# Two layers of post-norm attention and feed-forward: separate buffers for an item's two norms, independent MLP halves, and a new order of work

### What does this kernel compute?

```python
x = L0_attn_x                                             # (8, 256, 128)
x = _layernorm(x + _L0_attn_ref(x, ...))                  # latent attention, causal
x = _layernorm(x + _L0_ffn_ref(x, wg, W, b))              # 8 experts, top 1, capacity 256
x = _layernorm(x + _L1_attn_ref(x, Wq, bq, ...))          # attention, causal
h = relu(einsum('bsd,fd->bsf', x, quantize(W1)) + b1)     # d_ff = 512
x = _layernorm(x + einsum('bsf,df->bsd', h, quantize(W2)) + b2)
```

### What does the change do?

The statistics (`stats`, `mv`, `ve`, `rstd`, `nmean`, `shift`) get a plane and a semaphore for each of an item's two norms, and `x1`, the first norm's result, gets two planes, one for even and one for odd items. In layer 1 the second norm reads `acc`, where the sum is now made in place, and `y` belongs to the first norm alone. In the MLP, F 6 no longer waits for the evacuation of F 5, and F 7 runs over the quarters `c` outermost and waits for the evacuation of F 6 only ahead of quarter 2. The unread products go from 57 + 46 to 43 + 17, and the order strings of all five engines are new; of these the end of PE's is shown.

```diff
-EARLY, LATE = 57, 46
+EARLY, LATE = 43, 17
...
     "PE": """
...
-        pvmogogmfeefmgeemtpgfeemomeemmfeommeeoemmtgogfmmfgmmgfevetfemeemeoememoemmegmemegtommgoteegeeffeefoe
-        efoeeeeogogkfkkfgkkkkkgkkkkkkkkfkkkkkkkkfkkkkkkkkkkkgkkkkgkgkkkkkkg
+        ftfvgemmgemgmeemoeftmegememofmmoeeomemeftfvgemmgemgmmeeoeftmegememofeeoeoteeeggfeeofgeeofgeeofoffkkf
+        kkkgfkkkkgkkkkkgkkggggkg
...
-        stats = sb("stats", [128, NT, 6])
+        stats = sb("stats", [128, 2, NT, 6])
...
-        x1 = sb("x1", [128, NT, C])
+        x1 = sb("x1", [128, 2, NT, C])
...
             def power(it, which):
-                pool.wait_ge(var_ready, 2 * it.n + which + 1)
-                g.tensor_tensor(rstd[:, :], ve[:, :], neghalf[:, :], ALU.pow).then_inc(rstd_pow, 1)
+                pool.wait_ge(var_ready[which], it.n + 1)
+                g.tensor_tensor(rstd[:, which, :], ve[:, which, :], neghalf[:, :], ALU.pow).then_inc(rstd_pow[which], 1)
...
             def last_bias(it):
                 pool.wait_ge(x1_ready, it.n + 1)
+                until(pool, xo_ready, it.n)
...
             def normalise(it, which):
-                act.wait_ge(rstd_done, 2 * it.n + which + 1)
-                src = y if which == 0 or it.layer else acc
+                act.wait_ge(rstd_done[which], it.n + 1)
                 if which == 0:
-                    dst, signal = x1, x1_ready
+                    src, dst, signal = y, x1[:, it.par, :, :], x1_ready
+                    until(act, xo_ready, it.n - 1)
                 else:
-                    dst, signal = xo[:, it.par, :, :], xo_ready
+                    src, dst, signal = acc, xo[:, it.par, :, :], xo_ready
...
             def f_product(it, k):
-                if k in (2, 3, 5) or (k == 8 or it.layer and k == 6):
+                if k in (2, 3, 5) or (k == 8 and it.layer == 0):
                     gone(pe, "F", it, k - 1)
...
                 if k == 7 and it.layer:
                     gone(pe, "F", it, 5)
-                    gone(pe, "F", it, 6)
...
-            def mlp(k, dst):
+            def mlp(it, k, dst):
...
-                    for n in range(NT):
-                        for c in range(NF):
+                    for c in range(NF):
+                        if c == 2:
+                            gone(pe, "F", it, 6)
+                        for n in range(NT):
                             last = mm(dst[:, n * C:(n + 1) * C], hT[:, c, n * TILE:(n + 1) * TILE], w2T[:, c, :],
-                                      start=(c == 0), stop=(c == NF - 1))
+                                      start=(c == 0 and n == 0), stop=(c == NF - 1 and n == NT - 1))
...
             def f_step(it, k):
...
                 elif k == 3:
                     ready(dve, "F", it, k)
-                    until(dve, xo_ready, it.n)
+                    until(dve, x1_ready, it.n)
...
-                    v.tensor_tensor(y[:, :, :].rearrange("p n c -> p (n c)"), src[:, 0:T],
-                                    acc[:, :, :].rearrange("p n c -> p (n c)"), ALU.add).then_inc(taken[b], 1)
+                    both = acc[:, :, :].rearrange("p n c -> p (n c)")
+                    v.tensor_tensor(both, src[:, 0:T], both, ALU.add).then_inc(taken[b], 1)
                     gone(dve, "F", it, 7)
-                    statistics(y)
+                    statistics(acc, 1)
```

More of the change, by code:

```diff
@@ L160 @@
     "PE": """
[L161 to L165, removed]
@@ L166 @@
-        mfmfpemveeemmeepmgmeemgteeogmmegopggteeggeooegeeommeffeemmfoefemveeommpmmgogtmfmpfgmmeegfteemmepemfo
-        meevpeoeemmepmogmmgtommgmmpgfetevmfeemmefempemmfeoeemoetpemogvmgopgmmeegteemffpeemmmoeemmfemefmeeomt
-        pvmogogmfeefmgeemtpgfeemomeemmfeommeeoemmtgogfmmfgmmgfevetfemeemeoememoemmegmemegtommgoteegeeffeefoe
-        efoeeeeogogkfkkfgkkkkkgkkkkkkkkfkkkkkkkkfkkkkkkkkkkkgkkkkgkgkkkkkkg
+        paaavaaappppkkkkkkwkzkkwkkkzzkkkzkkkzkzpzpvzzkkwpkmzmmkkkzmmkkzmkkkzmmptmmkkkkzmkkkkmkkkekkeeteweepm
@@ new lines @@
+        meeommoeempmeeptvoopwffmeepfeemmfpweeopmmgomgpmmggggtmmggmgweepememmemeomtmpmoveeftfpeefwfepeomemepm
+        meegmogemepgogwtggpgmgomeegwmffeepfemmefmomommmgtmgpmpgeegvggteepgegwgemmeepeommepmweeopmmpfftmomfof
+        wpeemmmemepgemteogwgmegepggmmgeegoevgmmepoffmmpfomtfpwmeepeemgmeemgtommgpgoggmwggeepfefevgmemepofmmf
+        pomptmmgmgmtmgmgeeggmevgeegmpemegteepmemopoememememffeemmfoftmeoemvompmgmeegpmmeegogetepggvgogfmmfgm
+        emepeofmmpfteeevmopeepgoeegmmeffmemomtommgpmgfmpggmegegemeegtfemmoommeeffemmeegtoegmmgmmeefmgetmemeo
@@ L170 @@
+        fvemomepmemeotmemgemeopgfmpmfegememfgtveemmopfemmeoepememotegpveggmmgfmemepfmemeoptofememfmmoeeomeme
+        ftfvgemmgemgmeemoeftmegememofmmoeeomemeftfvgemmgemgmmeeoeftmegememofeeoeoteeeggfeeofgeeofgeeofoffkkf
+        kkkgfkkkkgkkkkkgkkggggkg
     """,
     "DVE": """
-        aaaaappapzazpwkzwzkzzzzpzpzmwzmmkmzpmmmmmhzmzpmwkmmhmmpmmmmhmmpmmmkhpwffpwfmkmpmmgcimmmmhiiiiffmmpik
-        mwpfmhpmgwckimmpiimmiimphikmffmmpmfmmphwgkciwipiiimmpimmmmpmmhkffpmwfmmkmphwgcmimmmpiimiimhmkpimmmmm
@@ L174 @@
-        hpffkwfwgmpicmmimimiimfpmfhmikmwpfmmmhpwgckimmpiiimimmpimfmfhmmfmmmmhmgpmimmciipiimmhimmmpmmmhffmmpm
-        fmmmhmmmgcimpmhiiiipimmffmmfmmmhmmfmmfpmmhgmmpmmfmhmmpmmmmhmmpgfmfmmmhmfmmmmppmhmgmmfmmfmmhmfmmpmmfh
-        fmmpgmmmmfhmmmmffmmhmmgmmfmmhmmmmmmhgfffffgfg
+        aaaaappapzapkzwzwzkzzzzpzwmzmmzmmzmphmmzmmkmmzhpwmmpmmmmhkppffmwpmfkmpwmmmghkicmmiimiimmpiwmmhmmpmmm
+        phkffpfwmmkmmpmgmcihpiiwiimkmpimffwmmfmmhmmpmmgmickhpiiiipwkimmpmmmpwmmhkffmpmfwmmpmmhmpkgcimwiiimim
+        pkimmffhmmpmfpmwmmhmgpickmmiimpiiwffkimmhpmfpmmmmhmgmicmmiimiimphmipmmmmmmffhmmfmmmhpmmgpcimmiiiifmf
@@ L177 @@
+        mhimmpmmfmpgmmhcmmpmffmimphmiimiimmimmfhmmfmmfmmhmmmgmmfmmhmmmmpmhpfmmfmmgmmhfpmmmpmmmhgmmfpmmfpmmfh
+        mmmmffmmhmmmmgmmfhmmmmffmmhmmmmgmmfhffgffffgg
     """,
     "ACT": """
-        paaaavpppwpkwkppvpwpkptwpkpeeeeetepoeeeeteekpwtoeepfweeekepeveneepgoeegpogtkwfpyeepntegeepwkgepegeoe
-        eepetkovpyefeeeepenwgtpokgwgpeveeeeppkeyoptwfppkeeeneewgtegpgpeekeeoeetpoveyetkwfeepewneegeevopgeeeg
-        potkfwpyeepneewgteekgpgposeeeeepesoyftnvpgtpegeeegseeepvesoeeeeptpyoptsfsepveeeneegeetgpeegeosteeeps
@@ L182 @@
-        eoeeeeefyoeeevengpotgpgesetefepeesyeepevoeenepgtgogpssteeveeefyeeeeeponeetgpgsvpgoeseeeteyepeefeeeet
-        onpgsvogeegeetpfseeeeyeoeeentgoggefetveeyeeeeoneegeetggtoeeeeeeyfeeoeeeengoggfyngggy
+        paaaavppppwkwkppvwptpkeeteeweepeeoeepeketpovpweepfkeepweenpgokpggtweeeyepetepoketevpfeeweepkeenpgeeo
+        eegpgtwpkoeeweyefeepontgpkgpgeeteevpewkeeepyeepweepokptfowpeeneeptgkeegwgeepeeoevkepypfotpweeneegpet
+        ekggpoweekeevpeepfyspostngtggeeevpeepeestepseeyeeoeefeeteoevpnpgseepgesegeeovtpeepeofsyteepespneegve
@@ L184 @@
+        oegeeptsopgfseeeeeteoyeeeneegteggefeteeeoyvepeneetoepgesepgsegeeftveepopyeesepensegevetggopeepyseetp
+        feseoeeoneetvgegegeeefteeeoyeeoneetvgegegeeefteeeoeyeeteneegogeegeefoeeoynfggnggggyy
     """,
     "POOL": """
-        mmmdmdmmdmmdrccccccmmccccdccmccmdcccncrccccmccmdymcnrmcdccccmcccccmcdymcccccnrcmdmcccccmdycmmdnccccr
-        mccmmdccccccymdcccccnrcccccccmmdymcnrmccdcccsccccccsynrccccsccccscccycssnccccccrcccccccsscccycccccnc
-        ccbsrcccyccscccnccccbrsscycccccccnccrbccsscccycccccccnccrsccccbscyccccncccbryccccccnccccrcbccccycccc
@@ L189 @@
-        crnccccbynby
+        mmmdmdmmdmcrcccccmccdccccmmdccmccnmccdrmyccccmccdmccmccdnccccrmccccmdmccyccccnmrdmccccmcdcycmcccmdcc
+        mnrmccdcmcccccmcccdcymnmccrccdmccmdcccccycsnsrcccccccscyscccccccccncrscccsccccycscccnscrccccccsscccc
+        ccyncccrccbccccyccnccrbccccscsccccyccnscccsccrcbyccscccscnccrbcccccccccycnccrbcccccccccyccncccrcbccc
+        ccccynrbnyby
     """,
     "SP": """
-        fxfxkqkqqxkmfxqkmmkqmxqkfmkqmsfqkmksfxxmqqksmkxqkmfqkmmkqxqfmkqssfmqkxqqkmskmxfqkqsmkmxqmkxqmkqskqmk
@@ L193 @@
-        xfmfqskqmkmxqkfmsqkmkfsqmkqmqkqmkffmmsmssss
+        xxffkqqkxqmkmfqxkmqkxqfkmmqkmsxqkfmqksqmfxkmqksqxkmqfmkqkxsmqfmkxqksqmkmqkmqskqmkxfxfqmkxsmqkxqmkfmq
+        ksmqkmxfqkmsqkmfqkmkqssfmkqmfqkmqkmfsmsmsss
     """,
@@ L352, in build @@
         y = sb("y", [128, NT, C])
-        stats = sb("stats", [128, NT, 6])
[L354 to L358, removed]
-        x1 = sb("x1", [128, NT, C])
+        stats = sb("stats", [128, 2, NT, 6])
+        mv = sb("mv", [128, 2, NT, 2])
+        ve = sb("ve", [128, 2, NT])
+        rstd = sb("rstd", [128, 2, NT])
+        nmean = sb("nmean", [128, 2, NT])
+        shift = sb("shift", [128, 2, NT])
+        x1 = sb("x1", [128, 2, NT, C])
         x1T = sb("x1T", [128, T])
@@ L414, in build @@
         f_dve = sem("f_dve")
-        var_ready = sem("var_ready")
+        var_ready = [sem(f"var_ready{w}") for w in range(2)]
         onehot_ready = sem("onehot_ready")
@@ L424, in build @@
         xr_done = sem("xr_done")
-        rstd_pow = sem("rstd_pow")
-        rstd_done = sem("rstd_done")
+        rstd_pow = [sem(f"rstd_pow{w}") for w in range(2)]
+        rstd_done = [sem(f"rstd_done{w}") for w in range(2)]
```

(42 more changed lines are left out.)

### What does the profiler show before the change?

The page is one execution under the profiler, slowest core; times in us unless marked ns, Lnnn a source line. Parts: engine busy times, 40 slices in busy tenths (PEclk is TensorE's granted clock), DMA queues, the critical chain, the costliest instruction groups (busy, mean ns, idle before and its releaser), DMA issues.

```text
span 461.8 us, 10543 instructions
## 1 busy us (share of the span) xinstructions
PE 423.5 (92%) x3688; PEld 291.9 (63%) x3688; DVE 303.6 (66%) x824; ACT 274.7 (59%) x599; POOL 213.1 (46%) x359
## 2 busy tenths in 40 slices
PE   3989999989999999999989899999999989999884
PEld 3546655656675765755756576676777767677552
DVE  3477766685768687865785868856676646675221
ACT  4534367825857557478185455846768656667622
POOL 1724245814746546455263242553647434545420
PEclk9989999979999999999999999999999979999998
DMA  5956442404512517125056222222322222221000
GB/s 157 158 108 89 87 97 65 109 2 71 99 32 61 107 39 136 44 51 89 16 111 98 57 60 57 53 61 61 83 60 57 69 66 48 51 52 34 13 13 12
DMA packets 52473, 31.60 MB, mean 68 GB/s; under 512 B 6539, under 2 KB 52118, under 8 KB 52374
## 3 DMA queue, kind: packets, MB, share of 16 engines
q1 hardware_dynamic: 52134, 30.93, 32.5%
q10 hardware_dynamic: 288, 0.01, 0.0%
HBM read 6.40 MB, written 2.10 MB: 18 GB/s over the span
## 4 chain that ended last, share of the span: by engine, by line
PE 52%; DVE 7%; SPq 6%; ACT 4%; issue 3%; DMA 2%; POOL 1%; ACTq 0%; POOLq 0%; DVEq 0%
SPq L515 6%; PE ps L1012 5%; PE ps L1089 5%; PE ps L992 4%; PE ps L963 4%; PE ps L1099 3%; PE ps L901 3%; PE ps L1095 2%; PE ps L997 2%; PE ps L1015 2%; PE ps L957 2%; DVE nm L1300 2%; PE ps L965 2%; PE ps L959 2%; DMA QS<-mT 2%
## 5 line engine op out<-in xcount | busy, mean ns | idle before, releaser
L738 ACT ACTIVATE prob<-ps 128x512 f32<-128x512 f32 x192 | 107.9, 595 | 33.8 <-PE ps L992 25.1
L603 POOL TENSOR_SCALAR_AFFINE_SELECT prob<-prob 128x256 f32<-128x256 f32 (+1 forms) x192 | 90.9, 489 | 68.8 <-ACT prob L738 67.0
L1300 DVE TENSOR_REDUCE nm<-ps 128x2 f32<-128x512 f32 x128 | 85.8, 685 | 28.6 <-PE ps L965 27.9
L963 PE MATMUL ps<-KS,QS 96*128 96x256 bf16 (+1 forms) x256 | 49.6, 277 | 4.4 <-DVE nm L1300 1.6
L992 PE MATMUL ps<-QS,KS 112*128 112x256 bf16 (+1 forms) x256 | 46.4, 278 | 4.8 <-DMA QS<-mT 2.3
L608 POOL TENSOR_TENSOR rstd<-ve,neghalf 128x2 f32<-128x2 f32 x32 | 23.1, 723 | 59.0 <-DVE nmean L1318 59.0
L1296 DVE TENSOR_REDUCE nm<-ps 128x4 f32<-128x512 f32 x64 | 43.8, 684 | 7.1 <-PE ps L959 6.3
L1012 PE MATMUL ps<-prob,vaug 128*32 128x256 f32 x512 | 41.3, 390 | 0.6 <-POOL prob L603 0.5
L965 PE MATMUL ps<-maskb,identb 128*128 128x256 bf16 x128 | 35.4, 277 | 0.0
L590 POOL TENSOR_TENSOR ks<-tb,cst 128x512 f32<-128x512 f32 x16 | 20.3, 1270 | 32.3 <-ACT tb L694 32.2
L901 PE MATMUL ps<-xT,WL 128*128 128x256 f32 x128 | 33.7, 387 | 0.7 <-DVE kc L1266 0.3
(11 more groups left out here) (210 smaller groups left out, 884.6 us busy)
## 6 DMA issues: line engine op xcount, KB each, us to landing
KS<-parts SPq DMA_DIRECT2D x48, 128.0 KB
QS<-parts SPq DMA_DIRECT2D x48, 128.0 KB
QS<-parts SPq DMA_DIRECT2D x96, 32.0 KB
KS<-parts SPq DMA_DIRECT2D x96, 32.0 KB
QS<-mT SPq DMA_DIRECT2D x32, 64.0 KB, 2.5
xin<-x SPq DMA_DIRECT2D x8, 128.0 KB, 2.7
xf<-x SPq DMA_DIRECT2D x8, 128.0 KB, 3.1
x_scratch<-xo SPq DMA_DIRECT2D x8, 128.0 KB, 2.5
```

The costliest lines, as they stand in the source:

```text
L603: g.affine_select(out=v, in_=v, compare_op=ALU.is_ge, fill=0.0, base=0, pattern=[[0, heads], [1, TILE]], channel_multiplier=-1).then_inc(c ...
L738: a_.activation(prob[:, (12 * it.n + k) % NP, :], ps[:, S2[k % 2], :], ACT.Exp).then_inc(taken[S2[k % 2]], 1)
L963: mm(dst[:, j * T:(j + 1) * T], head(QS, it, h, rows, slice(TILE, T)), head(KS, it, h, rows, slice(0, T)), start=(j == 0), stop=False)
L1300: v.tensor_reduce(nm[:, it.par, 1, h:h + 2], ps[:, b, :].rearrange("p (h t) -> p h t", h=2), AX.X, ALU.max, negate=True).then_inc(taken[b], 1)
```

### How fast was the old version?

| what | value |
|---|---|
| time, median of 3 runs | 462.18 us (459.41 to 463.95) |
| profiled execution, time and span | 463.39 us, span 461.8 us |
| mean granted clock of TensorE, share of full speed | 0.979 |
| PE busy | 423.5 us (92%), 3688 matmuls |
| DVE, ACT, POOL busy | 303.6 us (66%), 274.7 us (59%), 213.1 us (46%) |
| unread products (L926) | 103, busy 28.0 us |
| chain that ended last, largest shares | PE 52%, DVE 7%, SP queue 6% |

### What did the forecast say?

TensorE was taken to bound the kernel, busy 423.5 of 461.8 us, with a dependent chain deciding the end. Gains of 4.0 + 2.5 + 1.5 + 2.0 = 10 us off 462.2 gave 452 us, range 444 to 460.

### Did it help?

New time over old: 1.011, so slower.

The changed kernel takes 465.97 us (median of 6 runs) beside 460.8 us for the kernel before on the same chip; the ratio is 1.011, with a 95% interval of 1.007 to 1.015. It is slower by about 1%. The profiled execution took 466.88 us, its span is 465.3 us and the mean granted clock 0.960.

The account below looks back on a forecast made before the run.

Parts of the forecast that it names:

- The end: After the last item's attention: its chain of dependent steps gets shorter, 4.0 us by order plus 2.5 us by MLP halves.
- The wait of the last item's transpose: In the end, between divided attention rows and the transpose reading them: 4.0 of 4.8 us won by the new order.
- The MLP halves: In the last item's MLP: second evacuation directly follows the first, half the last product behind it; gain 2.5 us.
- The start: At the kernel's start: 14 fewer unread products, at most 3.0 us, taken as 1.5 since many fill waits.
- The body: In the body: separate statistics buffers and freed MLP halves win about 2 us net, the least certain term.
- The strongest way to the other side: New order costs 16 items 0.8 us waiting each (12.8), one low-clock stretch 3.4: about 472 us; slower by over 1% 0.08.

### Why was the prediction wrong?

The prediction was 452 us; the kernel takes 466 us. The body, which here is all up to the start of the last product of probabilities and values, grew by 9.5 us (433.44 to 442.90 us), and the end became 6.0 us shorter. The main cause is TensorE's clock: the new order leaves more and longer gaps in TensorE's work in the body, behind them the granted clock falls to 1.2 GHz, and the kernel spends 34.1 us of the body there instead of 17.1. That costs about 7 of the 9.5 us. It was shown by filling the gaps: with 97 unread products put where TensorE waited, the waits staying as they were, the kernel took 454.0 us, the low time fell from 34.1 to 3.4 us, and the jobs of the four stretches that had been low took 12.3 us less, while the rest from 60 us on took 1.4 us more. With 35 products ahead of the four low stretches alone it took 454.0 us too, on another chip, where the kernel before took 461.9 us. The new code is not to blame: with the order and the unread products of before and all of the new buffers and semaphores it took 458.5 us, 0.994 of the kernel before.

The clocks of the single executions point the same way. In the runs compared the kernel before ran at a mean granted clock of 0.978 to 0.996, the changed one at 0.958 to 0.969, and the one with 97 products in the gaps at 0.992 to 0.996. The clock is not all that makes executions differ: the kernel before took 461.1 and 461.8 us in its two with the highest clocks, 0.993 and 0.996, no less than in most others.

Point by point:

- **The end, a gain of 6.5 us: right, 6.0 us.** The wait of the last item's transpose, 4.8 us before, of which 4.0 were forecast as a gain, is gone. The timeline of the changed kernel shows it 0.06 us behind its operand:

```profile
445.95 0.29 DVE L1330 TENSOR_TENSOR on<-ps,rden 128x128 f32<-128x128 f32 x1
...
446.30 0.44 PE L1050 MATMUL ps<-cst,on 128*128 128x128 f32 x2 [0.30 <-DVE on L1330]
...
456.88 2.02 PE L1102 MATMUL ps<-w2T,hT 128*128 128x128 f32 x16 [0.16 <-ACT hT L782]
```

- **The MLP halves, a gain of 2.5 us: the size was right as far as the last product, 2.3 us, but the split is less than half of it.** From the start of the transpose of the first norm to the end of the last product it was 448.55 to 455.87 us, 7.3 us; now it is 453.88 to 458.90 us, 5.0 us. With the new code under the order and the unread products of before it was 445.21 to 451.54 us, 6.3 us: the split alone brought 1.0 us. There six unread products stand ahead of the last product (448.30 to 449.59 us); the other 1.3 us came with the new order, which has fewer of them. That the sum came out is in part luck. Two things went back in the changed kernel, which the chain of waits shows (start, duration, what):

```profile
451.82 0.43 PE ps L928 x2
452.25 1.78 PE ps L1102 x16
454.04 0.23 PE ps L1057 x2
...
454.73 1.14 PE ps L1096 x4
...
457.60 0.77 ACT xo L763 x2
...
458.50 0.73 POOL acc L622
...
459.33 0.43 DVE acc L1347
```

  The transpose of the last item's norm (L1057) stands behind the previous item's second MLP product (L1102), 2.2 us after its operand was ready at 451.66 us. And the sum with the bias (L622) now shares `acc` with the previous item's second norm (L763), and ends 0.3 us after the last product.

- **The start, a gain of 1.5 us for 14 products fewer: none is seen.** An estimate: if every weight load but those of the unread products counts with the usual step to the next, the kernel before has 40 of its 298 us behind it at 70.0 us and the changed one at 70.8 us. The start was not changed by itself in any run, so that the products had only filled waits is likely but not shown.

- **The body, a gain of 2 us: this is the step that failed.** The prediction took the body as TensorE's work plus its idle time, at the clock of before, and let separate buffers win from the idle time. The clock did not stay: low time went from 17.1 to 34.1 us, for about 7 us. And without the clock's part the body did not gain either, but grew by some 2.5 to 3 us (an estimate from the same jobs at the low and at the full clock), although 14 products are missing at its start.

- **The strongest way to the other side**, a new wait of 0.8 us in each of 16 items and one more low stretch, named both dangers and weighed them the wrong way round: 12.8 us for the waits and 3.4 us for the clock. What is not the clock came to 2.5 to 3 us; 17.1 us more at the low clock cost about 7. With its 3.4 us for one stretch, the prediction was near the price (2.5 and 3.0 us for two stretches of 6.8 us) and had the wrong number of them, and it put slower by over 1% at 8 in 100. A clock that had fallen twice past the start of the body before, at gaps of 0.6 and 1.7 us, was a reason to ask first what a new order does to the gaps.

The Trainium skill, page "TensorE: Matmul & The Clock Gate", section "HAM oscillation — how this bites in real kernels", counts the extra time of such stretches as half of the time spent at the low level. The traces show less: the same jobs took 12.3 us more in 30.7 us of low time, 0.40 of it, and from 0.36 to 0.47 in the single stretches. The same page, section "A second HAM failure mode: psum-queue depth-cycling", tells of frequent small idle times between groups of matmuls that let the clock swing; the stretch at 90.5 us, among four gaps of about half a microsecond, resembles it, though here the waits were for VectorE and ScalarE and the clock fell once.

### What carries over to other kernels?

Where TensorE sets the pace, a wait can cost more than its own length: behind it the clock can fall, and the work that follows took 1.6 to 1.9 times as long here. So compare orders of work by the gaps that they leave on TensorE and by the granted clock of each stretch, and only then by the waits removed. Here products that nobody reads paid in the gaps of the body, in a bank that was free there, and cost time on the chain of the last item. The gain in the end was real and stands alone: with the end's order changed and the body's left as it was the kernel took 454.7 us, 6.4 us less than before.

### What did the runs show of the hardware?

The granted clock fell behind gaps of 1.9 us, and in the midst of four of about half a microsecond (87.3 to 90.6 us; TensorE was busy for 1.0 of the 2.4 us from 88.0 on). The stretch at 254.3 us began some 2 us after the last of several gaps of 0.2 to 0.6 us (246.3 to 252.1 us), the one at 431.8 us 0.3 us after three of 0.4 to 0.8 us. It did not fall behind each such gap: in the changed kernel one of 1.90 us at 223.5 us had no low stretch behind it, and with 35 products a gap of 1.90 us at 220 us had one of 3.4 us. What decides between them is not seen in these traces and was not tried. Nor does the order alone fix the gaps: with the same order one long gap, a wait for the DMA that brings `QS`, was 1.66 us at 369 us in the kernel before and 1.73 us at 322.5 us in the one with the new code, each with a low stretch at its end or just behind it. Once down, the clock stayed down for 3.4, 6.8 or 10.2 us, with TensorE busy for 9.6 of 10.4 us in the stretch at 90.4 us.
